# GpSimd's indirect transfers one or two to a slot, and the first batch's routing behind its first scores

### What does this kernel compute?

```python
xn = _layernorm(x, axis=-1)
x = x + _L0_attn_ref(xn, ...) + _L0_ffn_ref(xn, ...)      # attention + experts
xn = _layernorm(x, axis=-1)
x = x + _L1_attn_ref(xn, ...) + _L1_ffn_ref(xn, ...)      # causal attention + FP4 network

# experts
topk_vals, topk_idx = jax.lax.top_k(x_flat @ gate_w + gate_b, 2)
topk_probs = jax.nn.softmax(topk_vals, axis=-1)
h = relu(einsum('td,edf->etf', x_flat, w1) + b1)          # D 128, F 512
y = einsum('etf,efd->etd', h, w2) + b2
```

### Which lines change?

The scatters stand one to a slot in place of two, the gathers two to a slot in place of three, and a new function `pace` makes GpSimd wait for the slot's own product with V (or its maxima) before it issues one. In one slot the other GpSimd work goes ahead of scatters and gathers. The first batch's logits stand two slots behind its first score step, so its routing, scatters and tiles all come later; the second batch's preparation follows the first batch's scatters. Up to three products stand in a slot during projections. The sums and remainders of the first four projection parts get four buffers in place of two, two of them borrowed from `hid` and `oT`, which need no buffer yet. Setting the second phase's K and V tiles to one moves behind the first projections.

```diff
-                    self.prepare(p + 1, self.start[p] + (2 if p else 4), self.projected[p - 1] + 1 if p else 0)
+                    self.prepare(p + 1, self.start[p] + 2 if p else self.gated[p] + 2 * T + 2,
+                                 self.projected[p - 1] + 1 if p else 0)
+                    if p == 0:
+                        self.tiles(p)
...
         for c in range(2 * T):
-            self.slot(i + 1 + c // 2)["pool"].append(("scatter", p, c))
-        first = max(i + 3 + T, self.moved + 1)
+            self.slot(i + 1 + c)["pool"].append(("scatter", p, c))
+        first = max(i + 3 + 2 * T, self.moved + 1)
         for n in range(2):
-            self.slot(max(i + 1 + T, self.moved + 1))["sp"].append(("wt", p, n))
-            self.slot(max(i + 2 + T, self.moved + 1))["sp"].append(("xs", p, n))
-        to = {0: self.start[1] + 2, 1: self.start[3] - 4, 2: self.start[5] - 4, 3: self.start[6] - 8}[b]
+            self.slot(max(i + 1 + 2 * T, self.moved + 1))["sp"].append(("wt", p, n))
+            self.slot(max(i + 2 + 2 * T, self.moved + 1))["sp"].append(("xs", p, n))
+        to = {0: self.start[1] - 10, 1: self.start[3] - 4, 2: self.start[5] - 4, 3: self.start[6] - 8}[b]
...
-                self.slot(i + t // 3)["pool"].append(("gather", p, k, t))
-            i = self.chain("comb", i + T // 3 + 2, [("comb", p, k, h) for h in range(NH)], 2)[-1] + 1
+                self.slot(i + t // 2)["pool"].append(("gather", p, k, t))
+            i = self.chain("comb", i + T // 2 + 1, [("comb", p, k, h) for h in range(NH)], 2)[-1] + 1
...
         at = self.chain("w", i, [("wq", k) for k in range(W_STEPS)])[-1]
+        at = max(at, self.start[0] - 6)
...
-            j = self.put(i + 1, ("lg", p))
+            j = self.put(i + 1 if p else self.start[0] + 2, ("lg", p))
...
+            s["pool"].sort(key=lambda e: e[0] in ("scatter", "gather"))
...
+                def pace(s, late=False):
+                    if s["pv"] is not None and not late:
+                        pool.wait_ge(s_pv, plan.steps[s["pv"]] + 1)
+                    elif s["quad"] is not None:
+                        pool.wait_ge(s_mr, 4 * (plan.quads[s["quad"]] + 1))
...
                         if e[0] == "scatter":
                             _, p, c = e
                             b = PHASES[p][1]
+                            pace(s)
...
                         if e[0] == "gather":
                             _, p, k, t = e
                             b = PHASES[p][1]
+                            pace(s, t % 2 == 1)
```

More of the change, by code:

```diff
@@ L73, in __init__ @@
             if layer == 0:
-                done = self.finish(p)
-                self.tiles(p)
+                self.finish(p)
+                if p:
+                    self.tiles(p)
             else:
@@ L97, in force, with put @@
         return i
-    def put(self, i, event):
-        while len(self.slot(i)["xs"]) >= 2:
+    def put(self, i, event, most=2):
+        while len(self.slot(i)["xs"]) >= most:
             i += 1
@@ L186, in prepare @@
         for h in range(NH):
-            i = self.put(i + 1, ("xT", p, h))
+            i = self.put(i + 1, ("xT", p, h), 3)
         first = i
@@ L191, in prepare @@
                 if layer == 0:
-                    i = self.put(i + 1, ("pj", p, q, h, "a"))
-                    i = self.put(i, ("pj", p, q, h, "b"))
+                    i = self.put(i + 1, ("pj", p, q, h, "a"), 3)
+                    i = self.put(i, ("pj", p, q, h, "b"), 3)
                     if p:
@@ L197, in prepare @@
                     else:
-                        self.slot(i + 1)["small"][0].append(("rem", p, q, h))
+                        self.slot(i + 1)["small"][3].append(("rem", p, q, h))
                     self.slot(i + 1)["act"].append(("hi", p, q, h))
@@ L201, in prepare @@
                 else:
-                    i = self.put(i + 1, ("pj", p, q, h, ""))
+                    i = self.put(i + 1, ("pj", p, q, h, ""), 3)
                     self.slot(i + 1)["act"].append(("mid", p, q, h))
@@ L232, in prepare @@
                 k = self.put(k + 1, ("turn", p, t))
+                self.place["pool"] = max(self.place["pool"], k)
                 self.ffn_done[p] = self.put(k + 1, ("down", p, t))
@@ L518, in freed, with sums, left @@
             return s_freed[who], k + 1
+        def sums(n):
+            return hid[n % 2][:, :] if n in (2, 3) else ra[:, n % 2, :]
+        def left(n):
+            return oT[n % 2][:, :] if n in (2, 3) else rb[:, n % 2, :]
         def quantized(w):
@@ L564, in _ @@
                                 sp.wait_ge(s_scr[q], 96 * (p + 1))
-                                sp.wait_ge(s_pre, 7)
+                                sp.wait_ge(s_pre, 7 if p else 5)
                                 if p >= 2:
@@ L665, in _ @@
                             nc.gpsimd.tensor_tensor(rstd[:, :], var[:, :], minus_half[:, :], ALU.pow).then_inc(s_rstd, 1)
-                            if p == 0:
-                                clear(1)
                         if e[0] in ("sum", "rem", "lo"):
@@ L673, in _ @@
                             pool.wait_ge(*freed(("pj", p, q, h, "b")))
-                            nc.gpsimd.tensor_tensor(ra[:, n % 2, :], ra[:, n % 2, :], rb[:, n % 2, :],
+                            nc.gpsimd.tensor_tensor(sums(n), sums(n), left(n),
                                                     ALU.add).then_inc(s_sum, 1)
@@ L677, in _ @@
                             pool.wait_ge(s_hi, n + 1)
-                            nc.gpsimd.tensor_tensor(rb[:, n % 2, :], ra[:, n % 2, :], parts[:, q, 0, half],
+                            nc.gpsimd.tensor_tensor(left(n), sums(n), parts[:, q, 0, half],
                                                     ALU.subtract).then_inc(s_rem, 1)
@@ L681, in _ @@
                             pool.wait_ge(s_mid, n + 1)
-                            nc.gpsimd.tensor_tensor(parts[:, q, 2, half], rb[:, n % 2, :], parts[:, q, 1, half],
+                            nc.gpsimd.tensor_tensor(parts[:, q, 2, half], left(n), parts[:, q, 1, half],
                                                     ALU.subtract).then_inc(s_lo, 1)
                             lows += 1
+                            if lows == 4:
+                                clear(1)
                         if e[0] == "scatter":
@@ L779, in _ @@
                         act.wait_ge(s_pv, plan.steps[s["pv"]] + 1)
+                        if k == 0:
+                            act.wait_ge(s_lo, 4)
                         if k >= 2:
@@ L790, in _ @@
                             act.wait_ge(s_sum, plan.parts0[p, q, h] + 1)
-                            copy(parts[:, q, 0, half], ra[:, n % 2, :]).then_inc(s_hi, 1)
+                            copy(parts[:, q, 0, half], sums(n)).then_inc(s_hi, 1)
                         else:
                             act.wait_ge(*freed(("pj", p, q, h, "")))
-                            copy(parts[:, q, 1, half], rb[:, n % 2, :]).then_inc(s_mid, 1)
+                            copy(parts[:, q, 1, half], left(n)).then_inc(s_mid, 1)
                     exps(s, (2, 3))
@@ L810, in _ @@
                             _, p, h = e
-                            if p == 0:
-                                act.wait_ge(s_pre, 7)
+                            if p < 2:
+                                act.wait_ge(s_pre, (5, 7)[p])
                             if p >= 2:
@@ L830, in _ @@
                             N = tile(*e[1:])
+                            if N == 0:
+                                act.wait_ge(s_rem, 4)
                             if N >= 2:
@@ L862, in _ @@
                             act.wait_ge(s_rem, plan.parts0[p, q, h] + 1)
-                            copy(parts[:, q, 1, HALF * h:HALF * h + HALF], rb[:, n % 2, :]).then_inc(s_mid, 1)
+                            copy(parts[:, q, 1, HALF * h:HALF * h + HALF], left(n)).then_inc(s_mid, 1)
                         if e[0] == "gates":
@@ L1200, in small_step @@
                         if b == 0:
-                            dve.wait_ge(s_pre, 7)
+                            dve.wait_ge(s_pre, 3)
                             dve.wait_ge(s_rc, 5)
@@ L1298, in small_step @@
                         dve.wait_ge(s_hi, n + 1)
-                        v.tensor_tensor(rb[:, n % 2, :], ra[:, n % 2, :], parts[:, q, 0, HALF * h:HALF * h + HALF],
+                        v.tensor_tensor(left(n), sums(n), parts[:, q, 0, HALF * h:HALF * h + HALF],
                                         ALU.subtract).then_inc(s_rem, 1)
@@ L1358, in _ @@
                             half = slice(HALF * h, HALF * h + HALF)
-                            if n >= 2:
+                            if n >= 4:
                                 dve.wait_ge(s_lo, n - 1)
                             if part == "a":
-                                ins = v.tensor_tensor(ra[:, n % 2, :], src[:, :], rc[:, half], ALU.mult)
```

(7 more changed lines are left out.)

### What did one profiled run look like?

How to read it: one execution, slowest core, us unless ns; L and a number is a source line. 1 busy time by engine, 2 the same in 40 slices (tenths; PEclk the granted TensorE clock), 3 DMA queues, 4 the chain that set the end, 5 groups by cost and what they waited for, 6 DMA issues and landing times.

```text
span 1773.3 us, 35212 instructions
## 1 busy us (share of the span) xinstructions
PE 1532.3 (86%) x10813; PEld 643.4 (36%) x10813; DVE 1350.8 (76%) x3482; ACT 1156.3 (65%) x2716; POOL 580.5 (33%) x530
## 2 busy tenths in 40 slices
PE   3389969888999999778999999688999978989996
PEld 1233423333334444223333454233444424334332
DVE  6698858759998677659898866577888867888881
ACT  2067758747888566447887755455888864766665
POOL 3302120111454233241544414311141464553530
PEclk8599989979999899869999989888999987999999
DMA  7423622211612113321711112512353200310000
GB/s 228 110 83 95 163 60 69 63 42 42 179 46 58 31 47 120 89 72 44 188 45 34 57 31 77 164 44 63 96 163 102 62 26 2 101 44 2 14 2 13
DMA packets 162918, 131.84 MB, mean 74 GB/s; under 512 B 30825, under 2 KB 130098, under 8 KB 162738
## 3 DMA queue, kind: packets, MB, share of 16 engines
q1 hardware_dynamic: 158642, 121.19, 25.1%
q0 software_dynamic: 4096, 8.40, 1.6%
HBM read 88.50 MB, written 40.50 MB: 73 GB/s over the span
## 4 chain that ended last, share of the span: by engine, by line
PE 58%; DVE 20%; issue 7%; ACT 6%; another core or an unknown queue 4%; POOL 4%; SPq 1%; DMA 1%; DVEq 0%; ACTq 0%; POOLq 0%
PE ring L493 38%; PE pO L493 16%; DVE mparts L1108 10%; ACT PR L771 4%; PE ring L496 4%; DVE junk L1112 1%; DVE xn L1175 1%; POOL rows_in L695 1%; DVE hs L1398 1%; DVE xr L1288 1%; DVE hs L1397 1%; DVE stats L1158 1%; ACT hid L834 1%; POOL rstd L665 1%
## 5 line engine op out<-in xcount | busy, mean ns | idle before, releaser
L771 ACT ACTIVATE PR<-ring 128x512 f32<-128x512 f32 (+3 forms) x1792 | 882.9, 557 | 351.8 <-PE ring L493 292.9
L1108 DVE TENSOR_REDUCE mparts<-ring 128x1 f32<-128x512 f32 x1280 | 811.0, 683 | 211.0 <-PE ring L493 152.9
L493 PE MATMUL pO<-PR,VX 128*9 128x512 f32 (+3 forms) x3584 | 449.0, 575 | 7.6 <-ACT PR L771 6.9
L493 PE MATMUL ring<-KX,QX 48*128 48x512 bf16 (+3 forms) x1792 | 341.4, 376 | 93.1 <-ACT PR L771 60.6
L493 PE MATMUL ring<-QX,KX 50*128 50x512 bf16 (+3 forms) x1792 | 339.6, 375 | 59.4 <-DVE mparts L1108 35.6
L493 PEld LDWEIGHTS ring<-QX,KX 50*128 50x128 bf16 x1792 | 89.7, 93 | 519.2 <-DVE mparts L1108 244.4
L1112 DVE CUSTOM_DVE_ANT_0 junk<-ring,diag 128x384 bf16<-128x384 f32 (+3 forms) x512 | 227.8, 487 | 65.3 <-PE ring L493 55.2
L721 POOL TENSOR_SCALAR bq<-bq 128x352 f32<-128x352 f32 (+1 forms) x40 | 47.1, 1177 | 449.9 <-ACT bq L871 439.2
L493 PEld LDWEIGHTS ring<-KX,QX 48*128 48x128 bf16 x1792 | 96.3, 95 | 187.6 <-issue 77.1
L834 ACT ACTIVATE hid<-ring,b1r 128x128 f32<-128x128 f32 x368 | 105.2, 369 | 52.6 <-PE ring L493 47.4
L710 POOL DMA_INDIRECT ra<-rows_out,at x64 | 61.2, 956 | 234.4 <-DMA rows_out<-yb 141.6
(11 more groups left out here) (156 smaller groups left out, 1507.6 us busy)
## 6 DMA issues: line engine op xcount, KB each, us to landing
scratch<-parts SPq DMA_DIRECT2D x96, 256.0 KB, 3.7
w1r<-in_w SPq DMA_DIRECT2D x92, 256.0 KB
w2r<-in_w SPq DMA_DIRECT2D x92, 256.0 KB
QX<-scratch SPq DMA_DIRECT2D x128, 96.0 KB, 3.2
KX<-scratch SPq DMA_DIRECT2D x64, 192.0 KB, 3.8
xg<-rows_in SPq DMA_DIRECT2D x92, 64.0 KB
rows_out<-yb SPq DMA_DIRECT2D x92, 64.0 KB
QX<-mT SPq DMA_DIRECT2D x256, 2.0 KB
```

The costliest lines, as they stand in the source:

```text
L493: return nc.tensor.matmul(dst, lhsT, rhs, start=start, stop=stop, **kw)
L771: nc.scalar.activation(PR[:, n % 2, HALF * j + off:HALF * j + HALF], ring[plan.bank("E", k)][:, off:HALF], ACT.Exp, scale=SCALE).then_inc( ...
L1108: v.tensor_reduce(dst, src[:, 0:w], axis=X, op=ALU.max).then_inc(s_mr, 1)
```

### How long did it take before?

| what | before |
|---|---|
| time, median of 3 | 1772.4 us (1769.4 to 1775.35) |
| profiled execution | 1775.41 us, span 1773.3 us |
| TensorE busy | 1532.3 us, 86% |
| VectorE busy | 1350.8 us, 76% |
| ScalarE busy | 1156.3 us, 65% |
| GpSimd busy | 580.5 us, 33% |
| indirect scatters | 64, 62.4 us |
| indirect gathers | 64, 61.2 us |
| chain that ended last | TensorE 58%, VectorE 20%, issue 7%, ScalarE 6%, another core or an unknown queue 4%, GpSimd 4% |

### Did it help?

Change in run time: -4.7%.

The changed kernel takes 1690.28 us (median of 4 runs, 1685.66 to 1693.12) where the kernel before took 1773.63 us on the same chip (1769.4 to 1775.35): a ratio of 0.9531, with a 95% interval of 0.9502 to 0.956, or 83 us less. The work is the same: TensorE runs 10,813 products in both, GpSimd 64 scatters and 64 gathers.

A forecast was written before the change was run, and what follows sets the result against it. The prediction saw two stretches that matter, the head and stalls in runs of indirect transfers, with TensorE the limit in the first phase. It summed 1772 - 20 + 16 - 40 = 1728 us, between 1690 and 1768.

The forecast's parts named there:

- The stalls: Runs of indirect transfers 1.26 us apart: the whole chain stands there, some 70 us; spreading and pacing them saves 40.
- other transfers held up behind a run: Reading of the chain's 4% of unnamed waits: other transfers wait behind scatter or gather runs and could slip in between.
- The head: First batch's routing, scatters and tiles before any attention score: moving them behind the first scores gains only about 5 us net.
- a hole while the first tile's rows were scattered: At the head, VectorE stands 15.16 us while TensorE waits for the first tile's rows; claimed to go, saving 15 us.
- earlier maxima: At the head, routing steps that delay the first maxima go too; an estimated 5 us saved.
- three tiles that move into the first phase: About three tiles from before the scores run where TensorE is the limit; some 8 us come back.
- crowding: All 23 tiles and the second batch's preparation squeezed into the first phase's second half; an estimated 8 us back.
- The strongest case for a slower time: Stalls belong to transfers, so nothing saved; TensorE waits in the crowded first phase; about 1790 us; chance of slower 0.11.

### Why the time came out as it did

The forecast was 1728 us, with a range of 1690 to 1768 us. The 1690.28 us lie 0.28 us inside its lower edge, and two of the four runs lie below it: that the range holds them is luck.

The main cause of the 83 us is that GpSimd's indirect transfers are no longer issued in long runs back to back: the longest run some 1.3 us apart was 16 transfers and is now six. With the pacing wait taken out of the changed kernel, and nothing else altered, the time went from 1690.28 to 1799.24 us. With spreading and pacing alone put into the kernel before, and the first batch's scatters left as they were, it went from 1769.35 to 1696.9 us.

Point by point:

- The stalls. The prediction said that a run of scatters or gathers, 1.26 us apart, makes the whole chain stand, that this was some 70 us, and that spreading would save 40 of them. The place and the sign were right; this term was mis-sized, and is the main reason that the forecast was 38 us too high. Spreading and pacing alone measured 72 us. The unnamed ones among the chain's 200 longest pieces fell from 65 to 6.8 us, so nearly all of them go and not four sevenths. Beyond that, a stall lets TensorE's clock fall: in 25 us with one run of scatters and no pacing the granted clock was 0.66, and 1.00 in the same window with pacing, and a pair of score products took 0.61 us just after the stall and 0.39 us before it. The whole kernel's TensorE time for the same products fell from 1532.3 to 1501.0 us; how many of the 83 us that is was not measured apart. The two levels are 1.2 and 2.4 GHz; the Trainium skill, "TensorE: Matmul & The Clock Gate", Part 1, says that the slow one is the default and that an idle TensorE returns to it, and the trace agrees (0.66 where TensorE was busy for 10.82 of 25 us).
- Why the engines stand. The prediction read the stalls as other transfers held up behind a run. No run bears this out. In a stall without pacing ScalarE and VectorE waited 10.12 and 7.19 us with TensorE's products done by the profile and no transfer among their inputs, the DMA engines were 11% busy, and 32 of 448 packets in those 18 us were not the scatters' own; and all 33 waits of this kind in the kernel before are for a semaphore that TensorE raises, none for a transfer's. What the trace shows late is TensorE's signals alone: without pacing 99 of its semaphore events stand more than 1.5 us behind a product's end, and those of ScalarE, VectorE and GpSimd within 0.04 us. The condition is shown too: in runs 1.26 us apart four transfers bring waits of up to 3.4 us and sixteen of more than 10, and 2.7 us apart there are none, even if GpSimd waits for nobody. Whether the products themselves end late or only their signals do, and what in the issue of transfers holds them up, stays open.
- The head, where the first batch is routed. The prediction took 20 us off (15 of a hole while the first tile's rows were scattered, 5 of earlier maxima) and put 16 back (8 for three tiles that move into the first phase, 8 for crowding), net about 4. The first accumulation ended 28 us sooner: the hole went, and the maxima began 9.5 us earlier and not 5. Over the whole first phase, spreading and pacing alone gained 18 us and the whole change 26, so the head kept 8 of its 28 us there. At the end the whole change stands 0.7% below spreading and pacing alone, about 13 us by the ratios, 5 us by the two profiles: a small net gain, as forecast, with both of its sides larger.
- The two parts need each other. The forecast added them. But without pacing the new order costs 30 us against the kernel before (1799.24 against 1769.35 us). The first batch's scatters used to run while TensorE waited for their rows anyway, and now fall among scores, where one unpaced run of 16 cost 16 us (39.95 against 23.87 us between the same two points). By the end of the first phase the unpaced kernel is 7 us behind the kernel before; the other 22 us come later and aren't accounted for.
- The strongest case for a slower time was that stalls belong to the transfers and not to their bunching. It falls: with all 128 transfers kept and GpSimd's memsets between them in place of any pacing, 2.7 us from one to the next, no unnamed wait was left.

### What carries over to other kernels?

Where several engines stop together and go on together with their inputs long done, look at what a third engine was issuing: here it was GpSimd, 4% of the chain and 33% busy. Put its transfers apart, by letting each wait for a piece of work that runs at the right pace, and not by giving GpSimd more to do, which delays the rows themselves (VectorE waited 50 us for them with three memsets behind each transfer, 162 us with six). Look also where two sets of transfers meet: there the changed kernel still issues up to six in a row, and has its last waits of this kind. And price a stall of TensorE with the slower clock that follows it, not by its length alone.

### What was not expected of the hardware?

- While indirect transfers of 128 rows are issued 1.26 us apart, TensorE's signals come late, by up to 18 us by the trace's modelled ends of products; ScalarE and VectorE stand for up to 11.5 us, and TensorE then waits for them. Behind two runs of sixteen this ended 3 us after the last transfer (at 138.11 us after 135.02 without pacing, at 236.35 after 233.43 in the kernel before). A transfer is 0.96 us of GpSimd; the Trainium skill, "Perfetto Trace Analysis", section "DMA Instruction — SWDGE (GPSIMD)", says that such an instruction's end in the profile is that of writing descriptors, not of moving data, and the trace agrees: in the kernel before, the last scatter of the first batch landed 2.24 us after it began.
- The signals of ScalarE, VectorE and GpSimd are not late in the same stalls: their semaphore events stand within 0.04 us of an instruction's end.
- The DMA engines needn't be loaded for it: their share was 0.11 in 25 us of the unpaced kernel that hold a stall of ScalarE of 10 us.
- Twice the distance, 2.7 us, was enough for no such wait to appear in the whole kernel.
